# A Mamba layer on one core: the gate's silu moved behind the convolution's silu, under one table load

## Chip, cores, metric

One core of a Trainium2 chip. The metric is the device time of one execution in microseconds, the median of the runs.

## What is computed

The input is x of shape (16, 32, 256, 64), float32. It is normalized in groups, seen as 16 sequences of 2048 tokens with 256 channels, and goes through a Mamba block, two layer norms with a feed-forward part between them, and a last layer norm; the input is added at the end. The part around the change:

```
xz = x @ in_proj_w.T + in_proj_b
xi, z = split(xz, 2, axis=-1)
xc = causal_depthwise_conv(xi, conv_w, width 4) + conv_b
xi = silu(xc)
x_dbl = xi @ x_proj_w.T            # dt, B, C
delta = softplus(dt @ dt_proj_w.T + dt_proj_b)
h_t = exp(delta_t * A) * h_{t-1} + (delta_t * xi_t) * B_t     # 16 states per channel
y_t = sum over states of h_t * C_t
y = (y + xi * Dp) * silu(z)
out = y @ out_proj_w.T
```

## The kernel before

The 32768 tokens are cut into 64 chunks of 512 tokens, four chunks to a sequence. Channels lie on the partitions, the 512 inner channels in four blocks of 128. The work is a software pipeline with one period per chunk. A period has 64 steps, 16 states times four channel blocks, and each step holds one scan on VectorE (L1047) of chunk c. Beside the scan of chunk c the same period runs the **front** of chunk c+1 (projections, convolution, both silus, softplus), the **back** of chunk c-1 (skip, gate, output projection, first norm, feed-forward part), the **end** of chunk c-2 (last norms, residual) and, early, the transposes of the input of chunk c+2. Which piece of work is issued at which step is written out by hand in each engine's own list of steps; every engine works its list strictly in order, and the engines are tied by semaphores.

What belongs to one step of the scan:

- ScalarE computes the decay exp(delta * A) into one of two PSUM banks, one step ahead of the scan (`decay`, L748; NDA = 2, LEAD = 1).
- GpSimd computes delta * u * B (`times_b`, L880), up to seven steps ahead.
- VectorE scans (L1047).
- TensorE transposes the scanned state, one token tile per step (`turn_h`, L498).
- VectorE scales three of four tiles by C and adds them up (`add_state`, L1060, the first state L1057), five steps behind the scan. ScalarE scales the fourth tile (`scale_last_tile`, L757, the tile hs), which TensorE adds up (L506). TensorE's transposes wait for hs, since hs frees their bank.

ScalarE's list also holds what needs other function tables. Decays, copies and norms run under the table set with exp and ln. Three bursts per chunk load another set, run one ACTIVATE of 128 x 2048 and load the first set back: the convolution's silu at step 35 (`silu_u`, loads at L705 and L709, silu at L708), softplus at step 51 (loads at L738 and L741, function at L740), and the gate's silu at step 58 (`silu_z`, loads at L712 and L715, silu at L714). `silu_u` waits for the convolution's last tap and for the output projection of the chunk that used the buffer u before. `silu_z` waits for the four copies of z into sz (`keep_z`, L701, at steps 22, 24, 26 and 28).

Who waits for the silus: TensorE's x projection (L464, steps 38 to 41), which needs the first one of its chunk; GpSimd's products delta * u at step 63 (L867), the first one; VectorE's last tap of the next chunk, both; GpSimd's gate (L904, steps 21 to 25 of the next period), both. They count on one semaphore, silu_set, two per chunk.

TensorE's list from step 35 on: transposes for the last norm (L584, steps 35 and 37), x projection (L464, 38 to 41), delta's projection (L482, 43 to 49), first feed-forward product (L550, 48 to 55), second one (L563, with its bias L566 and residual L569, steps 56 to 63) and the transposes of the input (L444, steps 59 and 61). ScalarE's copies that follow from these (L721, L735, L787, L666) stand between the decays in its list.

The fronts run 64 times: that of the first chunk ahead of all scans, the other 63 in periods.

Of the kernel before, what the change touches and what calls it, by code (L numbers as in the profile page):

```python
# [48 lines left out]
LN_SET = "natural_log_exp_and_others"  # L49
SILU_SET = "silu_and_others"  # L50
# [19 lines left out]
def layer_kernel(nc, x, consts, win_t, bin_c, convw, convb, wx, wc, wdt, alog, dpar, wout, n1g, n1b,  # L70
# [10 lines left out]
    with ExitStack() as ctx:  # L81
# [100 lines left out]
        def wait(eng, s, c, per, n):  # L182

            i, k = c
            if isinstance(i, int):
                v = (2 * i + k) * per + n
                if v > 0:
                    eng.wait_ge(s, v)
            else:
                assert 2 * FIRST_LOOPED * per + k * per + n > 0  # L190
                eng.wait_ge(s, i * (2 * per) + (k * per + n))

        def after(c, d):
            return (c[0], c[1] + d)

        def par(c):
            return c[1] % 2
# [447 lines left out]
        def _(act):  # L645
# [29 lines left out]
            def set_context(c):  # L675

                wait(act, conv_step, c, JB * (KC - 1), 0)
                wait(act, tap_set, c, JB, 0)
                wait(act, xi_set, c, JB, 0)
                if at_start(c):  # L680
                    act.activation(xi[:, :, 0:KC - 1], ident[:, 0:JB * (KC - 1)].rearrange("p (j k) -> p j k", j=JB),
                                   ACT.Identity, scale=0.0).then_inc(ctx_set, 1)
                else:
                    act.activation(xi[:, :, 0:KC - 1], xi[:, :, T:T + KC - 1], ACT.Identity).then_inc(ctx_set, 1)

            def keep_xi(c, j):
                wait(act, front_mm, c, GF, G_XI + j + 1)
                wait(act, ctx_set, c, 1, 1)
                act.activation(xi[:, j, KC - 1:], bank("front", G_XI + j), ACT.Identity,  # L689
                               bias=b_in[:, j:j + 1]).then_inc(xi_set, 1)  # L690

            def last_tap(c, j):

                wait(act, xi_set, c, JB, j + 1)
                act.activation(bank("front", G_XI + j), xi[:, j, KC - 1:], ACT.Identity, scale=w_cv[:, j, KC - 1:KC],  # L695
                               bias=b_cv[:, j:j + 1]).then_inc(tap_set, 1)

            def keep_z(c, j):
                wait(act, front_mm, c, GF, G_Z + j + 1)
                wait(act, gated, after(c, -2), JB, j + 1)  # L700
                act.activation(sz[:, par(c), j, :], bank("front", G_Z + j), ACT.Identity,  # L701
                               bias=b_in[:, JB + j:JB + j + 1]).then_inc(z_set, 1)

            def silu_u(c):
                nc.scalar.preload_act_table_set(SILU_SET)  # L705
                wait(act, conv_step, c, JB * (KC - 1), JB * (KC - 1))
                wait(act, back_mm, after(c, -2), GB, K_N1T)
                act.activation(u[:, par(c), :, :], v[:, :, :], ACT.Silu).then_inc(silu_set, 1)  # L708
                nc.scalar.preload_act_table_set(LN_SET)  # L709

            def silu_z(c):
                nc.scalar.preload_act_table_set(SILU_SET)  # L712
                wait(act, z_set, c, JB, JB)
                act.activation(sz[:, par(c), :, :], sz[:, par(c), :, :], ACT.Silu).then_inc(silu_set, 1)  # L714
                nc.scalar.preload_act_table_set(LN_SET)  # L715

            def keep_xd(c):
                wait(act, front_mm, c, GF, G_XD + 1)
                wait(act, b_stored, c, 16, 0)
                wait(act, front_mm, c, GF, 0)  # L720
                act.activation(xd[0:96 + R, :], bank("front", G_XD)[0:96 + R, :], ACT.Identity  # L721
                               ).then_inc(xd_set, 1)

            def keep_c(c):
                wait(act, front_mm, c, GF, G_C + 1)
                wait(act, summed, after(c, -2), NS * QV, NS * QV)
                wait(act, scaled, after(c, -2), NS, NS)
                act.activation(cs[:, par(c), :, :], bank("front", G_C)[:, 0:Q * NS], ACT.Identity).then_inc(cs_set, 1)


            def keep_dt(c, j):
                wait(act, front_mm, c, GF, G_DT + j + 1)
                wait(act, da_set, after(c, -1), STEPS, 0)
                wait(act, du_set, after(c, -1), JB, 0)
                act.activation(delta[:, par(c), j, :], bank("front", G_DT + j), ACT.Identity).then_inc(dt_set, 1)  # L735

            def softplus(c):
                nc.scalar.preload_act_table_set(SOFTPLUS_SET)  # L738
                wait(act, dt_set, c, JB, JB)
                act.activation(delta[:, par(c), :, :], delta[:, par(c), :, :], ACT.Softplus).then_inc(sp_set, 1)  # L740
                nc.scalar.preload_act_table_set(LN_SET)  # L741
# [73 lines left out]
            def front_step(c, s):  # L815
                if s == 3: set_context(c)
                if s in (4, 10, 18, 20): keep_xi(c, (4, 10, 18, 20).index(s))
                if s in (5, 11, 19, 21): last_tap(c, (5, 11, 19, 21).index(s))
                if s in (22, 24, 26, 28): keep_z(c, (s - 22) // 2)
                if s == 35: silu_u(c)  # L820
                if s == 42: keep_xd(c)
                if s in (44, 46, 48, 50): keep_dt(c, (s - 44) // 2)
                if s == 51: softplus(c)
                if s == 53: keep_c(c)
                if s == 58: silu_z(c)

            def early_step(c, s):
                if s in (60, 62): scale_x(c, (s - 60) // 2)
# [3 lines left out]
            for s in range(STEPS):  # L832
                front_step((0, 0), s)
                early_step((0, 1), s)
# [3 lines left out]
            def period(c, parts):  # L838
                for s in range(STEPS):
                    if s + LEAD < STEPS and "scan" in parts: decay(c, s + LEAD)  # L840
                    if s + LEAD >= STEPS and "front" in parts: decay(after(c, 1), s + LEAD - STEPS)
                    n = (s - 9) // 4
                    if s % 4 == 1 and n >= 0 and "scan" in parts:
                        scale_last_tile(c, n)
                    if s % 4 == 1 and n < 0 and "back" in parts:
                        scale_last_tile(after(c, -1), NS + n)
                    if s == 8 and "back" in parts: keep_y(after(c, -1))
                    if s in (37, 39) and "scan" in parts: keep_xres(c, (s - 37) // 2)
                    if "end" in parts: end_step(after(c, -2), s, "front" not in parts)
                    if "back" in parts: back_step(after(c, -1), s)  # L850
                    if "front" in parts: front_step(after(c, 1), s)
                    if exists(after(c, 2)): early_step(after(c, 2), s)
# [339 lines left out]
```

## Time and profile before

| what | value |
|---|---|
| median of 3 runs | 8941.24 us (8940.46 to 8942.4) |
| the profiled execution | 8948.96 us, its span 8947.2 us |
| mean granted TensorE clock | 0.941 of full speed |
| ScalarE busy | 5727.5 us in 8532 instructions |

The profile is of one execution. PE is TensorE's matmul (PEld its weight load), DVE VectorE, ACT ScalarE, POOL GpSimd, SP SyncE. Times in a timeline count from the start of the span. A bracket at the end of a timeline row gives how long the engine sat idle before the instruction and what released it. Rows with x2 or more hold several neighbouring instructions of one kind. The ends of matmuls are modelled. The granted clock is a share of 2.4 GHz: 1.00 is that, 0.50 is 1.2 GHz.

### The profile page before, as it was taken

The page shows a single profiled execution, that of the slowest core. Times are in us where ns is not written, and L with a number is a line of the kernel's source. Part 1 is how long each engine was busy: PE and PEld are TensorE (multiplying, and loading weights), DVE is VectorE, ACT ScalarE, POOL GpSimd, SP SyncE. Part 2 cuts the span into 40 slices and gives each one's busy share as a digit, 9 for nine tenths or more (in the row PEclk, how much of TensorE's full clock was granted, in tenths as well). Part 3 has the DMA queues.
Part 4 walks back from the last instruction along what each step waited for, and adds up shares of the span by engine and source line. Part 5 has one row for each costly group of instructions (what it writes and reads, how often), then busy time and mean ns, then how long its engine had stood idle before and what let it go on. Part 6 is the DMA issues. An engine that isn't in the chain of part 4 may idle for free.

```text
span 8947.2 us, 108351 instructions
## 1 busy us (share of the span) xinstructions
PE 7033.3 (79%) x32552; PEld 4394.3 (49%) x32552; DVE 7982.4 (89%) x9948; ACT 5727.5 (64%) x8532; POOL 6922.9 (77%) x6468
## 2 busy tenths in 40 slices
PE   5777778878778788787877778787787887788786
PEld 4444445545445445444544445454454554445444
DVE  5998998998998998989989989989989989899896
ACT  1666666666666666666666666666666666666664
POOL 1787877877877877778877878878778777787776
PEclk7899999999999999999999999999999999999998
DMA  5111111111111111111111111111111111111111
GB/s 177 40 39 48 43 41 46 46 41 46 43 41 46 41 46 46 38 46 48 39 46 43 41 48 44 41 46 43 41 48 42 42 46 38 46 48 38 46 41 31
DMA packets 415259, 415.10 MB, mean 46 GB/s; under 512 B 280642, under 2 KB 347587, under 8 KB 414676
## 3 DMA queue, kind: packets, MB, share of 16 engines
q1 hardware_dynamic: 414676, 408.16, 14.9%
q8 instruction: 264, 4.33, 0.2%
q14 instruction: 319, 2.61, 0.1%
HBM read 372.45 MB, written 35.65 MB: 46 GB/s over the span
## 4 chain that ended last, share of the span: by engine, by line
PE 36%; DVE 27%; issue 20%; ACT 13%; POOL 3%; DVEq 1%; DMA 1%; SPq 0%; POOLq 0%; ACTq 0%
DVE h L1047 12%; PE ps L498 10%; DVE y L1060 8%; PE ps L563 4%; PE ps L506 4%; ACT ps L748 3%; PE ps L482 3%; PE ps L550 3%; ACT hs L757 3%; PE ps L530 3%; POOL dbu L880 2%; PE ps L464 2%; DVE ps L1034 2%; DVE st L1092 2%; PE ps L454 2%
## 5 line engine op out<-in xcount | busy, mean ns | idle before, releaser
L880 POOL TENSOR_TENSOR dbu<-du,bb 128x512 f32<-128x512 f32 x4096 | 5164.4, 1275 | 1380.3 <-DVE h L1047 1370.9
L1047 DVE TENSOR_TENSOR_SCAN h<-ps,carry,dbu 128x512 f32<-128x512 f32 x3072 | 3863.7, 1272 | 377.0 <-ACT ps L748 367.0
L498 PE MATMUL ps<-cst,h 128*128 128x128 f32 x16384 | 2723.0, 293 | 1743.3 <-ACT hs L757 1071.1
L748 ACT ACTIVATE ps<-delta,a_neg 128x512 f32<-128x512 f32 x4096 | 2805.8, 688 | 1841.3 <-DVE h L1047 1834.5
L498 PEld LDWEIGHTS ps<-cst,h 128*128 128x128 f32 x16384 | 1985.6, 149 | 3515.6 <-ACT hs L757 1508.5
L1060 DVE SCALAR_TENSOR_TENSOR y<-ps,cs,y 128x512 f32<-128x512 f32 x2880 | 2103.0, 730 | 232.7 <-PE ps L498 223.9
L1047 DVE TENSOR_TENSOR_SCAN h<-ps,dbu 128x512 f32<-128x512 f32 x1024 | 1225.1, 1211 | 166.9 <-ACT ps L748 165.5
L454 PE MATMUL ps<-xn,w_in 128*128 128x512 f32 x2048 | 1151.6, 647 | 8.2 <-DVE v L1034 6.3
L506 PE MATMUL ps<-hs,cst 128*128 128x512 f32 x2048 | 1057.9, 598 | 0.0
L757 ACT ACTIVATE hs<-ps,cs 128x512 f32<-128x512 f32 x1024 | 688.2, 672 | 11.4 <-PE ps L498 11.4
L550 PE MATMUL ps<-h,w_f 128*128 128x512 f32 x1024 | 567.7, 639 | 0.9 <-ACT h L782 0.9
L563 PE MATMUL ps<-w_f,ff 128*128 128x256 f32 x2048 | 533.5, 383 | 22.3 <-ACT ff L787 22.3
L530 PE MATMUL ps<-w_out,u 128*128 128x256 f32 x2048 | 527.7, 381 | 6.6 <-POOL u L904 6.6
L867 POOL TENSOR_TENSOR du<-delta,u 128x512 f32<-128x512 f32 x256 | 317.3, 1272 | 210.3 <-ACT delta L740 199.4
L454 PEld LDWEIGHTS ps<-xn,w_in 128*128 128x128 f32 x2048 | 353.7, 204 | 150.3 <-issue 99.8
L1034 DVE SCALAR_TENSOR_TENSOR ps<-xi,w_cv,ps 128x512 f32<-128x512 f32 x512 | 383.3, 749 | 49.3 <-ACT ps L695 14.3
L563 PEld LDWEIGHTS ps<-w_f,ff 128*128 128x128 f32 x2048 | 358.7, 190 | 125.9 <-issue 61.6
L530 PEld LDWEIGHTS ps<-w_out,u 128*128 128x128 f32 x2048 | 360.4, 191 | 94.2 <-issue 60.2
L888 POOL COPY carry<-h 128x4 f32<-128x4 f32 x768 | 145.9, 190 | 320.6 <-DVE h L1047 320.6
L787 ACT ACTIVATE ff<-ps,b_f 128x512 f32<-128x512 f32 x256 | 174.8, 683 | 301.3 <-PE ps L550 301.3
L689 ACT ACTIVATE xi<-ps,b_in 128x512 f32<-128x512 f32 x256 | 175.7, 686 | 244.1 <-PE ps L454 244.1
L904 POOL TENSOR_TENSOR u<-u,sz 128x512 f32<-128x512 f32 x256 | 326.6, 1276 | 0.0
(102 smaller groups left out, 7421.1 us busy)
## 6 DMA issues: line engine op xcount, KB each, us to landing
bb<-b_rows SPq DMA_DIRECT2D x512, 512.0 KB, 3.7
xt<-in_x SPq DMA_DIRECT2D x64, 512.0 KB, 4.1
xw<-in_x SPq DMA_DIRECT2D x128, 256.0 KB, 5.2
out<-xt SPq DMA_DIRECT2D x128, 256.0 KB, 3.5
u<-in_x SPq DMA_DIRECT2D x8, 2048.0 KB, 9.2
sz<-in_x SPq DMA_DIRECT2D x8, 2048.0 KB, 9.7
b_rows<-xd SPq DMA_DIRECT2D x64, 32.0 KB, 3.8
w_in<-in_win_t SPq DMA_DIRECT2D x1, 1024.0 KB
```

What stands on the lines that cost most here:

```text
L454: mm = pe.matmul(bank("front", g), w_in[:, f, j * P:(j + 1) * P], xn[:, par(c), f, :], start=(f == 0), stop=(f == FB - 1))
L498: mm = pe.transpose(turned_bank(n, q)[:, j * P:(j + 1) * P], state(c, n)[:, j, q * P:(q + 1) * P], ident)
L506: pe.matmul(ps[:, YS0, :], ident, hs[:, n % 2, :], start=(n == 0), stop=(n == NS - 1)).then_inc(y_summed, 1)
L530: pe.matmul(dst[:, r * DM:(r + 1) * DM], u[:, par(c), j, q * P:(q + 1) * P], w_out[:, j, :], start=(j == 0), stop=False)
L550: mm = pe.matmul(back_bank(K_FF1 + m), w_f1[:, f, m * P:(m + 1) * P], h1[:, f, :], start=(f == 0), stop=(f == FB - 1))
L563: pe.matmul(dst[:, r * DM:(r + 1) * DM], ff[:, m, q * P:(q + 1) * P], w_f2[:, m, :], start=(m == 0), stop=False)
L748: act.activation(decay_bank(s), delta[:, par(c), j, :], ACT.Exp, scale=a_neg[:, j, n:n + 1]).then_inc(da_set, 1)
L757: act.activation(hs[:, n % 2, :], turned_bank(n, Q - 1), ACT.Identity, scale=cs[:, par(c), Q - 1, n:n + 1]).then_inc(scaled, 1)
L880: pool.tensor_tensor(dbu[:, n % 2, j, :], du[:, j, :], bb[:, g % 2, r, :], ALU.mult).then_inc(dbu_set, 1)
L1034: dve.scalar_tensor_tensor(out=v[:, j, :] if k == 0 else acc, in0=xi[:, j, k:k + T], scalar=w_cv[:, j, k:k + 1], in1=acc, op0=ALU.mult, op ...
L1047: dve.tensor_tensor_scan(state(c, n)[:, j, :], decay_bank(s), dbu[:, n % 2, j, :], 0.0 if at_start(c) else carry[:, n, j:j + 1], ALU.mult, ...
L1060: dve.scalar_tensor_tensor(out=dst, in0=src, scalar=cn, in1=dst, op0=ALU.mult, op1=ALU.add).then_inc(summed, 1)
```

## The change

The two bursts for silu become one, at step 35: load of the silu set, the convolution's silu, the gate's silu, load of the exp and ln set. The gate's burst at step 58 and its two loads are gone. Nothing else differs.

```diff
--- before.py
+++ after.py
@@ -701,15 +701,11 @@
                 act.activation(sz[:, par(c), j, :], bank("front", G_Z + j), ACT.Identity,
                                bias=b_in[:, JB + j:JB + j + 1]).then_inc(z_set, 1)
 
-            def silu_u(c):
+            def silu(c):
                 nc.scalar.preload_act_table_set(SILU_SET)
                 wait(act, conv_step, c, JB * (KC - 1), JB * (KC - 1))
                 wait(act, back_mm, after(c, -2), GB, K_N1T)
                 act.activation(u[:, par(c), :, :], v[:, :, :], ACT.Silu).then_inc(silu_set, 1)
-                nc.scalar.preload_act_table_set(LN_SET)
-
-            def silu_z(c):
-                nc.scalar.preload_act_table_set(SILU_SET)
                 wait(act, z_set, c, JB, JB)
                 act.activation(sz[:, par(c), :, :], sz[:, par(c), :, :], ACT.Silu).then_inc(silu_set, 1)
                 nc.scalar.preload_act_table_set(LN_SET)
@@ -817,12 +813,11 @@
                 if s in (4, 10, 18, 20): keep_xi(c, (4, 10, 18, 20).index(s))
                 if s in (5, 11, 19, 21): last_tap(c, (5, 11, 19, 21).index(s))
                 if s in (22, 24, 26, 28): keep_z(c, (s - 22) // 2)
-                if s == 35: silu_u(c)
+                if s == 35: silu(c)
                 if s == 42: keep_xd(c)
                 if s in (44, 46, 48, 50): keep_dt(c, (s - 44) // 2)
                 if s == 51: softplus(c)
                 if s == 53: keep_c(c)
-                if s == 58: silu_z(c)
 
             def early_step(c, s):
                 if s in (60, 62): scale_x(c, (s - 60) // 2)
```

## Rows read from the trace of the kernel before

**Rows 1.** Page, part 1: busy us, share of the span, instructions.

```profile
PE 7033.3 (79%) x32552; PEld 4394.3 (49%) x32552; DVE 7982.4 (89%) x9948; ACT 5727.5 (64%) x8532; POOL 6922.9 (77%) x6468
```

**Rows 2.** Page, part 4: chain that ended last, by engine.

```profile
PE 36%; DVE 27%; issue 20%; ACT 13%; POOL 3%; DVEq 1%; DMA 1%; SPq 0%; POOLq 0%; ACTq 0%
```

**Rows 3.** ScalarE groups: busy, mean ns | idle before, releaser.

```profile
L748 ACT ACTIVATE ps<-delta,a_neg 128x512 f32<-128x512 f32 x4096 | 2805.8, 688 | 1841.3 <-DVE h L1047 1834.5
...
L712 ACT ACT_TABLE_LOAD x64 | 82.1, 1283 | 1.1
```

**Rows 4.** ScalarE timeline, convolution's burst: start us, us, instruction [idle].

```profile
4337.77 1.28 ACT L705 ACT_TABLE_LOAD   x1
4339.06 1.92 ACT L708 ACTIVATE u<-v 128x2048 f32<-128x2048 f32 x1
4341.00 1.28 ACT L709 ACT_TABLE_LOAD   x1
4342.30 0.69 ACT L748 ACTIVATE ps<-delta,a_neg 128x512 f32<-128x512 f32 x1
4342.92 0.76 ACT L801 ACTIVATE xt<-ps,ln_b,ln_g 128x512 f32<-128x512 f32 x1
```

**Rows 5.** VectorE timeline, the same burst.

```profile
4343.09 1.28 DVE L1047 TENSOR_TENSOR_SCAN h<-ps,carry,dbu 128x512 f32<-128x512 f32 x1 [1.33 <-ACT ps L748]
```

**Rows 6.** TensorE timeline, the same burst.

```profile
4344.93 0.66 PE L498 MATMUL ps<-cst,h 128*128 128x128 f32 x4 [3.84 <-ACT hs L757]
```

**Rows 7.** ScalarE timeline, gate's burst of that chunk.

```profile
4385.94 1.28 ACT L712 ACT_TABLE_LOAD   x1
...
4389.17 1.28 ACT L715 ACT_TABLE_LOAD   x1
4390.47 1.30 ACT L748 ACTIVATE ps<-delta,a_neg 128x512 f32<-128x512 f32 x2
```

**Rows 8.** VectorE timeline, gate's burst and behind it.

```profile
4391.29 2.46 DVE L1047 TENSOR_TENSOR_SCAN h<-ps,carry,dbu 128x512 f32<-128x512 f32 x2 [2.12 <-ACT ps L748]
...
4402.59 0.75 DVE L1060 SCALAR_TENSOR_TENSOR y<-ps,cs,y 128x512 f32<-128x512 f32 x1 [1.17 <-PE ps L498]
```

**Rows 9.** Windows: PE, PEld, DVE, ACT, POOL busy; PEclk, DMA, GB/s.

```profile
4384.21:4403.07 18.86, 18.65 (x104) 14.11 (x104) 14.68 (x17) 13.90 (x18) 15.23 (x14) 1.00 0.24 64
4403.07:4474.00 70.93, 53.63 (x237) 33.34 (x238) 69.87 (x91) 38.76 (x63) 57.78 (x49) 0.90 0.08 30
```

**Rows 10.** Windows behind the softplus burst, two chunks.

```profile
4104.94:4110.00 5.06, 5.06 (x23) 3.00 (x24) 5.06 (x7) 2.66 (x6) 3.92 (x5) 1.00 0.00 0
4376.80:4379.90 3.10, 3.08 (x9) 1.94 (x10) 3.10 (x4) 0.88 (x3) 2.19 (x2) 0.50 0.00 0
```

**Rows 11.** ScalarE timeline, table loads of three chunks.

```profile
4097.88 1.28 ACT L738 ACT_TABLE_LOAD   x1
...
4112.42 1.28 ACT L712 ACT_TABLE_LOAD   x1
...
4200.40 1.28 ACT L705 ACT_TABLE_LOAD   x1
...
4233.26 1.28 ACT L738 ACT_TABLE_LOAD   x1
...
4369.76 1.28 ACT L738 ACT_TABLE_LOAD   x1
```

**Rows 12.** Windows behind the convolution's burst, two chunks.

```profile
4210.00:4212.70 2.70, 2.59 (x6) 1.08 (x5) 2.70 (x4) 2.70 (x6) 2.63 (x3) 0.50 0.00 0
4346.00:4349.60 3.60, 3.32 (x12) 1.79 (x10) 3.60 (x5) 3.43 (x6) 3.44 (x6) 0.53 0.00 0
```

**Rows 13.** Timelines of ScalarE and GpSimd, first chunk.

```profile
201.07 1.28 ACT L712 ACT_TABLE_LOAD   x1
...
204.80 1.26 POOL L880 TENSOR_TENSOR dbu<-du,bb 128x512 f32<-128x512 f32 x1
```

**Rows 14.** VectorE timeline, first scan.

```profile
209.04 3.45 DVE L1047 TENSOR_TENSOR_SCAN h<-ps,dbu 128x512 f32<-128x512 f32 x3 [35.41 <-ACT ps L748]
```

## Prediction

> **What bounds the kernel now.** I started with the page's engine shares: VectorE is the busiest at 89%, then TensorE and GpSimd, and ScalarE, the engine that is edited, is at 64% [rows 1]. That would make VectorE the bound everywhere. The chain of waits says otherwise: TensorE's lines hold 36% of it, VectorE's 27%, ScalarE's 13% [rows 2]. So a chunk has stages with different bounds, and the edit moves work between two of them. The grouped lines say that ScalarE spent 1834.5 us waiting for scans before its decays, and that a table load takes 1283 ns [rows 3]. ScalarE matters where it is in one long burst and the scan has used up the one decay that it has in hand.
>
> Then I laid the three engines' timelines over one chunk (the one whose first burst starts at 4337.77; the others repeat it with small differences).
>
> The convolution's burst (step 35): the load starts at 4337.77, the silu at 4339.06, the second load at 4341.00, the next decay at 4342.30 [rows 4]. VectorE then sat idle for 1.33 us until that decay [rows 5]. TensorE, which needs the scaled tile that ScalarE makes a little later, sat idle for 3.84 us [rows 6]. All engines resume from ScalarE: nothing covers this burst.
>
> The gate's burst (step 58): load at 4385.94, second load at 4389.17, next decay at 4390.47 [rows 7]. VectorE lost 2.12 us to it [rows 8]. But in the stretch from 4384.21 to 4403.07, in which TensorE runs the second feed-forward product and the transposes, TensorE was busy for 18.65 of 18.86 us at a granted clock of 1.00, and VectorE for only 14.68; in the stretch behind it VectorE was busy for 69.87 of 70.93 [rows 9]. The hand-over shows in VectorE's timeline: at 4402.59 it had waited 1.17 us for TensorE's transposes [rows 8]. So in steps 56 to 63 TensorE is the bound, VectorE has 4.18 us to spare, and the stall of 2.12 is paid out of it.
>
> **The change, part by part.** Of 64 chunks, the first has its projections ahead of the scan; 63 run beside a scan and are counted here.
>
> *The gate's silu arrives at step 35.* Its inputs are ready: the last copy of the gate comes at step 28, seven steps earlier. It has no other wait, so no wait is added, and behind it on ScalarE's queue stand the load back and the decay that VectorE already waits for. Its length is that of the silu in front of it, 1.92 us; neighbouring ACTIVATEs overlap by some 0.08 (0.69 long, the next one 0.62 later) [rows 4], so the burst grows by 1.84. Bounds: 1.84 with the overlap, 1.94 if it has a silu's full spacing to what follows (4339.06 to 4341.00). I take 1.84, since two ACTIVATEs stand next to each other. VectorE and TensorE both already wait there, so all of it is on the path: **+1.84 per chunk**. TensorE's gap becomes about 5.7 us; the x projection (step 38) stands behind the transpose in TensorE's queue and can't fill it. No DMA moves, and SP's queue waits for neither silu.
>
> *The gate's burst leaves step 58, with its two loads.* 4390.47 less 4385.94 is 4.53 us of ScalarE [rows 7]; the stall of 2.12 on VectorE goes. Late next is TensorE, which was busy all through. What it can gain there is its idle time, 18.86 less 18.65, or 0.21 [rows 9]. Bounds: 0, and 2.12 if the scan set the pace after all. I take **-0.10**, the middle of what TensorE's row leaves, because that row is of the very stretch. The multiplication by the gate, on GpSimd, is at step 21 of the next period and waits for both silus: either place is early.
>
> A rule of the Trainium skill speaks for the edit: ScalarE: Activation LUTs, section Table sets: the hidden batching unit, says to batch activation calls by table set, and the section What ACT_TABLE_LOAD costs puts a switch at about 1.28 us of load and as much again of drain. The trace agrees on the load [rows 3] and shows no drain of that size beside it: by the rule two switches, some 5.3 us per chunk, would go (an estimate of that page's figures), by the rows the bursts' sum shrinks by the two loads, 2.6 us, of which the path sees nothing.
>
> *The clock.* After the softplus burst (step 51) TensorE's clock falls in some chunks: for the same work it was 0.50 at 4376.80 and 1.00 at 4104.94 [rows 10]. It was 0.50 in the other two of these four chunks in a row too, so three of four pay. The price is the distance from the softplus load to the gate's load: 16.18 us against 14.54, or 1.64 [rows 7, 11]. Which chunk pays is a matter of when the gap falls, and every later gap is shifted. From none to four of four can pay: -1.23 to +0.41 per chunk on average. Nothing in the rows picks one; I take 1.5 of four, the middle of none and today's three: **-0.61**. After the convolution's burst every chunk already has a low stretch [rows 12]; one of four has a longer one, and its way from that load to the softplus load is 32.86 us against 31.99 (4200.40 to 4233.26, and 4337.77 to 4369.76) [rows 4, 11, 12]. Bounds: all four like the longer, +0.65 per chunk, or none of it, -0.22. I take 0, since a gap that long does not occur before.
>
> *The first chunk.* There the gate's burst (4.53 us from 201.07 on) stands right before the first decay, which came so late that the first scan waited; its other input was ready when GpSimd's first product ended at 204.80 + 1.26 [rows 13]. The scan starts at 209.04 [rows 14]. Between 0 and 3.0 us go once; I take 3.
>
> *Sum.* 1.84 - 0.10 - 0.61 = 1.13 per chunk; 63 of them are 71.2; less 3 is **+68 us**. The profiled execution took 8948.96 us, 1.8 more than its span, so it would come to 9017; it stands 7.7 above the median of the runs, 8941.24, so the forecast is 8941.24 + 68 = **9009 us**.
>
> **The rivals.**
>
> *The scan sets the pace at step 58 too (not slower).* Place: VectorE's wait of 2.12. If TensorE's busy stretch has slack that the model of its ends hides, that wait comes back in full: 1.84 - 2.12 = -0.28, 63 times -17.6, with the first chunk's 3: 8920.6. It decides itself at 4402.59: if VectorE still waits for TensorE there, this rival is dead. For it: VectorE's stall is real, and 89% busy. Against it: 18.65 of 18.86. Chance 9%, half of it on either side of the limit for faster.
>
> *ScalarE's own load is what counts.* Then the two loads with their gaps, 2 x 1.30, go from the path, 63 times 2.60 or 164 us: 8777. This is the page's batching rule as a mechanism here. Against it: 1834.5 us of waits for the scan [rows 3]. Chance 2%.
>
> *The longer gap costs clock.* All four chunks pay after softplus (+0.41) and all have the longer stretch after the convolution (+0.65): 1.84 + 0.41 + 0.65 = 2.90, no gain at step 58, 63 times: +183, 9124. Chance of most of this 6%; a part of it (softplus alone, 2.25 per chunk, 9083 without the first chunk's 3) another 8%.
>
> *The change doesn't do what it says:* the loads stand in the trace one for one where the code asks for them, so two fewer per chunk it will be; under 1%.
>
> **How the numbers follow.** The mechanism of my forecast (path grows at step 35, nothing returns at 58) has about 88% with the clock's variants; the single number is the middle clock. Its low end: no chunk pays after softplus and TensorE's idle goes, 1.84 - 0.21 - 1.23 = 0.40, 25 us, which with the first chunk's 3 is 8963. Its high end for the softplus clock alone is 9083. For 8 in 10 I take **8965 to 9070**, leaving out the rival on the other side, the longer stretches, and the outermost clock. A measurement can tell some 0.2%, 18 us, from no change. Faster by that (below 8923): half of the first rival and the second, 6%. The same (to 8959): the other half and the lowest clock, 7%. Slower: 87%.
>
> **What would show it.** Right: four loads per chunk in place of six; VectorE's stall after the convolution's load near 3.2 us, TensorE's gap there near 5.7; no stall at step 58, and in its place VectorE waiting more in total for TensorE's transposes in steps 58 to 63, with TensorE busy end to end as before. The chunk's length grows by about 1.1 us, and the rest of it is read from the stretches at 0.50. Wrong: if VectorE runs through steps 58 to 63 without waiting for TensorE, the second term is -2.12; if TensorE's gap grows by clearly less than 1.84, something fills it that I did not see; if the softplus stretches at 0.50 are in all chunks or in none, the clock's term is off by up to 1 us per chunk.

## The result, and the profile after

The changed kernel takes 9030.65 us (median of 4 runs, 9006.15 to 9040.44) against 8941.82 us for the one before (4 runs, one more than in the table ahead): a ratio of 1.0094, 95% interval 1.0081 to 1.0107, so 0.9% slower. The forecast was 9009, in a range of 8965 to 9070. The profiled execution took 9031.77 us, its span is 9030.0.

ScalarE does less and the kernel takes longer. The page's engine shares and its chain by engine answer to [rows 1, 2]:

```profile
PE 6988.7 (77%) x32552; PEld 4360.7 (48%) x32552; DVE 7981.6 (88%) x9948; ACT 5559.1 (62%) x8404; POOL 6920.8 (77%) x6468
...
PE 35%; DVE 27%; issue 20%; ACT 14%; POOL 2%; DMA 1%; DVEq 1%; SPq 0%; POOLq 0%; ACTq 0%
```

ScalarE issued 128 instructions fewer, two table loads for each of 64 chunks, and was busy for 168 us less. Its share of the chain rose from 13 to 14%.

ScalarE's timeline of the common burst at step 35, in one chunk, answers to [rows 4]:

```profile
3809.21 1.28 ACT L705 ACT_TABLE_LOAD   x1
3810.50 1.92 ACT L708 ACTIVATE u<-v 128x2048 f32<-128x2048 f32 x1
3812.33 1.89 ACT L710 ACTIVATE sz<-sz 128x2048 f32<-128x2048 f32 x1
3814.24 1.28 ACT L711 ACT_TABLE_LOAD   x1
3815.53 0.69 ACT L744 ACTIVATE ps<-delta,a_neg 128x512 f32<-128x512 f32 x1
```

From the first load to the next decay it is 6.32 us, where it was 4.53 (4342.30 less 4337.77). VectorE's and then TensorE's timeline at that burst, the answers to [rows 5, 6]:

```profile
3816.32 1.28 DVE L1042 TENSOR_TENSOR_SCAN h<-ps,carry,dbu 128x512 f32<-128x512 f32 x1 [3.12 <-ACT ps L744]
```

```profile
3818.16 1.12 PE L498 MATMUL ps<-cst,h 128*128 128x128 f32 x4 [5.63 <-ACT hs L753]
```

VectorE's wait went from 1.33 to 3.12 us and TensorE's from 3.84 to 5.63: both by 1.79, the whole growth of the burst.

In steps 56 to 63, which the gate's burst has left, VectorE's timeline (its waits alone) answers to [rows 8], and the windows of the same stretch and of the rest of the chunk to [rows 9]:

```profile
3864.91 0.75 DVE L1055 SCALAR_TENSOR_TENSOR y<-ps,cs,y 128x512 f32<-128x512 f32 x1 [1.92 <-PE ps L498]
...
3874.05 0.75 DVE L1055 SCALAR_TENSOR_TENSOR y<-ps,cs,y 128x512 f32<-128x512 f32 x1 [1.17 <-PE ps L498]
```

```profile
3855.66:3874.53 18.87, 18.66 (x104) 14.12 (x104) 15.38 (x18) 9.50 (x15) 16.83 (x16) 1.00 0.30 84
3874.53:3945.38 70.85, 49.63 (x238) 30.26 (x239) 70.06 (x92) 39.21 (x64) 58.08 (x49) 1.00 0.09 30
```

The stall of 2.12 us for a decay is gone; in its place VectorE waits 1.92 us for TensorE's transposes, and the hand-over behind it is the same 1.17 us as before. TensorE is busy for 18.66 of 18.87 us, where it was 18.65 of 18.86. ScalarE's load there fell from 13.90 to 9.50, and the stretch is not a hundredth shorter. Over the whole span the pages' groups of these sums, before and after, give VectorE's wait for TensorE's transposes as 329.0 us where it was 223.9:

```profile
L1060 DVE SCALAR_TENSOR_TENSOR y<-ps,cs,y 128x512 f32<-128x512 f32 x2880 | 2103.0, 730 | 232.7 <-PE ps L498 223.9
L1055 DVE SCALAR_TENSOR_TENSOR y<-ps,cs,y 128x512 f32<-128x512 f32 x2880 | 2104.9, 731 | 342.6 <-PE ps L498 329.0
```

### The profile page after: what moved, and what is told of

The parts are those of the page before. It is cut to its first block, busy times and chain, and to the rows that moved or that the text cites. A ratio compares the mean times of both kernels' runs of the same rounds, so it can differ in the third digit from the quotient of the medians.

```text
span 9030.0 us, 108223 instructions
## 1 busy us (share of the span) xinstructions
PE 6988.7 (77%) x32552; PEld 4360.7 (48%) x32552; DVE 7981.6 (88%) x9948; ACT 5559.1 (62%) x8404; POOL 6920.8 (77%) x6468
## 4 chain that ended last, share of the span: by engine, by line
PE 35%; DVE 27%; issue 20%; ACT 14%; POOL 2%; DMA 1%; DVEq 1%; SPq 0%; POOLq 0%; ACTq 0%
DVE h L1042 12%; PE ps L498 10%; DVE y L1055 8%; PE ps L563 4%; PE ps L506 4%; ACT ps L744 4%; PE ps L482 3%; ACT hs L753 3%; PE ps L550 3%; PE ps L530 2%; PE ps L464 2%; DVE ps L1029 2%; PE ps L454 2%; DVE y L1052 1%; DVE st L1087 1%
## 5 line engine op out<-in xcount | busy, mean ns | idle before, releaser
L498 PEld LDWEIGHTS ps<-cst,h 128*128 128x128 f32 x16384 | 1959.2, 148 | 3636.7 <-ACT hs L753 1648.7
L1055 DVE SCALAR_TENSOR_TENSOR y<-ps,cs,y 128x512 f32<-128x512 f32 x2880 | 2104.9, 731 | 342.6 <-PE ps L498 329.0
L454 PE MATMUL ps<-xn,w_in 128*128 128x512 f32 x2048 | 1122.4, 632 | 7.8 <-DVE v L1029 5.9
L506 PE MATMUL ps<-hs,cst 128*128 128x512 f32 x2048 | 1077.8, 609 | 0.0
L563 PE MATMUL ps<-w_f,ff 128*128 128x256 f32 x2048 | 533.4, 383 | 22.3 <-ACT ff L783 22.3
L563 PEld LDWEIGHTS ps<-w_f,ff 128*128 128x128 f32 x2048 | 358.7, 190 | 126.0 <-issue 61.6
L506 PEld LDWEIGHTS ps<-hs,cst 128*128 128x128 f32 x2048 | 320.9, 198 | 0.7 <-ACT hs L753 0.7
```

The lines of the kernel that those rows point to most:

```text
L454: mm = pe.matmul(bank("front", g), w_in[:, f, j * P:(j + 1) * P], xn[:, par(c), f, :], start=(f == 0), stop=(f == FB - 1))
L498: mm = pe.transpose(turned_bank(n, q)[:, j * P:(j + 1) * P], state(c, n)[:, j, q * P:(q + 1) * P], ident)
L506: pe.matmul(ps[:, YS0, :], ident, hs[:, n % 2, :], start=(n == 0), stop=(n == NS - 1)).then_inc(y_summed, 1)
L563: pe.matmul(dst[:, r * DM:(r + 1) * DM], ff[:, m, q * P:(q + 1) * P], w_f2[:, m, :], start=(m == 0), stop=False)
L1055: dve.scalar_tensor_tensor(out=dst, in0=src, scalar=cn, in1=dst, op0=ALU.mult, op1=ALU.add).then_inc(summed, 1)
```

## The experiments

Each chunk can be cut at events that all kernels share: the load ahead of the convolution's silu (step 35), the first matmul of the first feed-forward product (step 48), the starts of the first and the last timeline row of the second one's products with its weights (L563 before and after; steps 56 and 63), and the next chunk's load. The table has the mean lengths in us over the 4th to the 62nd chunk, from each kernel's timelines; the experiments below refer to it.

| kernel | median us | 35 to 48 | 48 to 56 | 56 to 63 | 63 to next 35 | chunk |
|---|---|---|---|---|---|---|
| before | 8941.8 | 26.89 | 19.28 | 16.44 | 73.06 | 135.67 |
| changed | 9030.7 | 28.97 | 18.80 | 16.44 | 72.97 | 137.18 |
| e1: no gate's silu | 8938.4 | 26.95 | 19.28 | 16.44 | 73.06 | 135.72 |
| e2: convolution's silu twice | 9054.3 | 29.09 | 18.89 | 16.45 | 72.97 | 137.40 |
| e3: own loads at 35 | 9266.2 | 31.90 | 19.54 | 16.44 | 72.98 | 140.86 |
| e4: more loads at 58 | 9155.8 | 27.29 | 19.26 | 19.59 | 72.95 | 139.08 |
| e5: merged, softplus at 57 | 8887.3 | 29.61 | 15.34 | 16.57 | 73.23 | 134.74 |
| e6: softplus at 57, gate at 61 | 8883.3 | 27.47 | 15.33 | 16.55 | 75.28 | 134.63 |
| e7: softplus at 57, gate at 53 | 8992.3 | 27.57 | 17.64 | 18.03 | 73.16 | 136.40 |
| e8: convolution's silu at 33 | 9259.1 | 34.44 | 19.19 | 16.44 | 70.69 | 140.76 |
| e9: merged at 33, softplus at 57 | 9096.7 | 35.45 | 15.34 | 16.56 | 70.86 | 138.21 |
| changed, once more | 9062.3 (one run) | 29.25 | 19.13 | 16.44 | 72.95 | 137.76 |

In e8 and e9 the first load comes two steps earlier, so some 2.4 us (73.06 less 70.69) go from the last stretch to the first.

### The removal alone

```diff
             def silu_z(c):
-                nc.scalar.preload_act_table_set(SILU_SET)
                 wait(act, z_set, c, JB, JB)
-                act.activation(sz[:, par(c), :, :], sz[:, par(c), :, :], ACT.Silu).then_inc(silu_set, 1)
-                nc.scalar.preload_act_table_set(LN_SET)
+                act.activation(sz[:, par(c), 0, 0:1], sz[:, par(c), 0, 0:1], ACT.Identity).then_inc(silu_set, 1)
```

> Kernel before with the gate's silu and its two table loads left out (a copy of one element per partition stands in for it, at step 58), so the output lacks silu(z). It is the removal of the change without its addition. Stage theory (steps 56 to 63 go at TensorE's pace, the burst at 58 is hidden): VectorE's stall of 2.12 us there goes, its waits for TensorE grow by about as much, the second feed-forward product still takes 16.44 us from its first to its last matmul, and the time stays at 8942, within 15 us. Scan's-pace theory (each VectorE stall counts): 63 x 2.12 = 134 us less, 8808. Clock theory (the change acts through a longer TensorE gap at step 35): also no change here, since that gap stays at 3.8 us.

Measured: 8938.36 us (10 runs), ratio 0.9996, interval 0.9987 to 1.0005. Windows of steps 56 to 63 and VectorE's timeline there:

```profile
4376.22:4395.08 18.86, 18.66 (x104) 14.12 (x104) 14.80 (x17) 9.62 (x16) 15.21 (x14) 1.00 0.24 62
```

```profile
4385.47 0.75 DVE L1058 SCALAR_TENSOR_TENSOR y<-ps,cs,y 128x512 f32<-128x512 f32 x1 [1.92 <-PE ps L498]
```

4.53 us of ScalarE per chunk taken out altogether, and nothing comes back. The scan's-pace theory, which wanted 8808, has fallen: the stall of 2.12 us was VectorE's spare time, and becomes a wait of 1.92 us for TensorE.

### The addition alone

```diff
             def silu_u(c):
...
+                act.activation(u[:, par(c), :, :], v[:, :, :], ACT.Silu).then_inc(first_silu, 1)
+                wait(act, first_silu, c, 1, 1)
                 act.activation(u[:, par(c), :, :], v[:, :, :], ACT.Silu).then_inc(silu_set, 1)
```

> Kernel before with the convolution's silu done twice in its burst at step 35 (the second after the first is done); the gate's burst stays at 58. It is the addition of the change without its removal. Stage theory: the burst grows by 1.92 to 2.1 us, VectorE's stall from 1.33 to about 3.3 and TensorE's gap from 3.83 to about 5.8; the time is that of the changed kernel, 9031, within 45 us for the clock and the slightly longer burst (8990 to 9075). Scan's-pace theory: the changed kernel also got 2.12 us back at step 58, which this one does not: 9031 + 134 = 9165. If the addition were hidden: 8942.

Measured: 9054.26 us, ratio 1.0124, interval 1.0107 to 1.0141. TensorE's timeline at step 35 and VectorE's at step 58:

```profile
4395.71 1.12 PE L499 MATMUL ps<-cst,h 128*128 128x128 f32 x4 [5.78 <-ACT hs L760]
```

```profile
4440.22 2.46 DVE L1050 TENSOR_TENSOR_SCAN h<-ps,carry,dbu 128x512 f32<-128x512 f32 x2 [2.11 <-ACT ps L751]
```

TensorE's gap is 5.78 us, a little over the changed kernel's 5.63 (the second silu here starts after the first has ended), the stall of 2.11 at step 58 is still there, and the chunk is 1.73 longer than before. With the first experiment this splits the change: the addition makes all of the loss, the removal gives nothing. The addition alone costs 112 us, some 23 more than the change: the longer gap, 0.15 us per chunk, is some 9 of them, and the rest was not worked out.

### Table loads where nothing covers them

```diff
-                if s == 35: silu_u(c)
+                if s == 35:
+                    silu_u(c)
+                    silu_z(c)
...
-                if s == 58: silu_z(c)
```

> The changed kernel with the gate's silu under its own two table loads, directly behind the convolution's burst at step 35 (six loads per chunk as before). Stage theory: at step 35 nothing covers ScalarE, so the two loads cost their full 2.6 us: TensorE's gap there 5.62 + 2.6 = 8.2, the time 9031 + 63 x 2.6 = 9195, within 50 for the clock. Theory that table loads are hidden wherever they stand: 9031, within 25.

Measured: 9266.15 us, ratio 1.036, interval 1.0345 to 1.0375. TensorE's timeline at step 35:

```profile
4496.56 1.11 PE L498 MATMUL ps<-cst,h 128*128 128x128 f32 x4 [8.34 <-ACT hs L757]
```

The gap is 8.34 us where 8.2 were expected, so the two loads with their gaps cost 2.71 us on the path, in full. The time misses the expected 9195 by 71 us, 21 more than was allowed for the clock. By the table the chunk is 3.68 longer than the changed kernel's; 2.71 are the gap, 0.74 lie in steps 48 to 56, where a low clock decides between lengths. So sharing a load does pay, in the place where the load is on the path. The change shares it there, but first brought the burst there.

### How much cover step 58 has

```diff
             def silu_z(c):
+                nc.scalar.preload_act_table_set(SILU_SET)
+                nc.scalar.preload_act_table_set(LN_SET)
                 nc.scalar.preload_act_table_set(SILU_SET)
```

> Kernel before with two more table loads in the gate's burst at step 58 (the silu set, the exp and ln set, then as before), which makes that burst 7.1 us long in place of 4.53. Stage theory: of VectorE's 4.18 us to spare in that stretch 2.12 are used, so 2.06 are left for the 2.57: 0 to 0.6 us per chunk reach the path, 8942 to 8980. Scan's-pace theory: 63 x 2.57 = 162 us more, 9104.

Measured: 9155.80 us, ratio 1.0237, interval 1.0222 to 1.0252: my theory missed by 176 us. The scan's-pace theory, which the first experiment had ruled out, missed by 52. VectorE's timeline, TensorE's, and the window of steps 56 to 63:

```profile
4486.15 2.46 DVE L1049 TENSOR_TENSOR_SCAN h<-ps,carry,dbu 128x512 f32<-128x512 f32 x2 [4.69 <-ACT ps L750]
```

```profile
4488.82 0.66 PE L498 MATMUL ps<-cst,h 128*128 128x128 f32 x4 [1.62 <-ACT hs L759]
```

```profile
4476.50:4498.53 22.03, 20.33 (x104) 15.58 (x104) 14.79 (x17) 16.49 (x20) 15.28 (x15) 0.92 0.20 54
```

Steps 56 to 63 grew by 3.15 us for 2.57 us of loads. The cover is not what VectorE has to spare over the whole stretch: TensorE has to wait as soon as the scaled tile hs, which stands behind the burst in ScalarE's list, is later than its own list gets there. It waited 1.62 us for it, so some 0.95 of the 2.57 were covered. The other 1.5 us of the growth have no wait: the granted clock of the stretch was 0.92 in place of 1.00, with its low part behind this wait, and TensorE's busy time rose from 18.65 to 20.33 for the same 104 matmul instructions. The gate's burst of 4.53 us had stood within about a microsecond of the end of its cover.

### Into the covered stretch: softplus

Of the three bursts two were exposed. These two kernels use the finding in the other direction: first the changed kernel with softplus in the place that the gate has left,

```diff
-                if s == 51: softplus(c)
+                if s == 57: softplus(c)
```

> The changed kernel with the softplus burst moved from step 51 to step 57, into the stretch that goes at TensorE's pace and which the gate's burst has left. Stage theory: at 51 ScalarE holds up TensorE for 2.89 us and VectorE for 3.92 us, at 57 a burst of 4.5 us is hidden as the gate's was at 58; the 2.89 us go from the path, 63 x 2.89 = 182, and some of the low clock behind them: 9031 - 182 = 8849, down to 8790. That beats both kernels. Against it: GpSimd's products need softplus, and with only six steps left they may come late for the first scans of the next period; then up to 3 us per chunk come back, 8849 + 190 = 9039. Theory that a burst costs the same wherever it stands: 9031.

then the kernel before with both in the stretch:

```diff
-                if s == 51: softplus(c)
+                if s == 57: softplus(c)
...
-                if s == 58: silu_z(c)
+                if s == 61: silu_z(c)
```

> The kernel before with the softplus burst moved from step 51 to 57 and the gate's from 58 to 61, so that both stand in the stretch at TensorE's pace and only the convolution's is left outside. Stage theory, if both are hidden: 63 x 2.89 = 182 us less than before and up to 63 x 1.2 = 76 more for the clock behind softplus: 8942 - 182 = 8760, down to 8684. If the stretch covers only one burst of 4.5 us (with two more loads at 58 its cover was used up after about 1 us), the second costs 2 to 4 us per chunk: 8760 + 126 to 252 = 8886 to 9012. Theory that a burst costs the same wherever it stands: 8942.

Measured: 8887.28 us for the first (ratio to before 0.9938, interval 0.9922 to 0.9955) and 8883.25 for the second (0.9933, 0.9919 to 0.9948). Both beat both kernels. Windows of steps 48 to 56 and 56 to 63 of the first:

```profile
4337.01:4352.34 15.33, 14.39 (x60) 7.13 (x58) 14.46 (x16) 9.72 (x18) 10.23 (x10) 1.00 0.13 40
4352.34:4371.34 19.00, 18.69 (x104) 14.10 (x104) 14.77 (x18) 14.20 (x18) 14.48 (x14) 1.00 0.22 51
```

Steps 48 to 56 shrink by 3.46 us against the changed kernel and the burst's new place costs 0.13: it is hidden. GpSimd was not late: VectorE waits for its products twice in the whole execution, for 35.1 us, of which 34.7 lie ahead of the very first scan. The time is 38 us above the expected 8849; by the table 0.64 us per chunk came back in steps 35 to 48 and 0.26 in the last stretch. VectorE's timeline of the second kernel has the price of step 61:

```profile
4361.47 1.28 DVE L1047 TENSOR_TENSOR_SCAN h<-ps,carry,dbu 128x512 f32<-128x512 f32 x1 [2.35 <-ACT ps L748]
```

There the burst reaches into the next period, which goes at VectorE's pace, and the last stretch is 2.22 us longer than before: with the bursts at 57 and 61 the covered stretch holds one of them, the case with the forecast of 8886 to 9012, which the time misses by 3. Other pairs of steps were not tried. So one of the two silus is on the path, either way at about 2 us, and the kernels come out alike.

### Where else the bursts could stand

```diff
-                if s == 51: softplus(c)
+                if s == 57: softplus(c)
...
-                if s == 58: silu_z(c)
+                if s == 53: silu_z(c)
```

> The kernel before with softplus moved from step 51 to 57 and the gate's burst from 58 to 53, directly behind the fourth tile that ScalarE scales for TensorE at that step. If it is this order that hides a burst (TensorE does not need ScalarE's next scaled tile until four steps later), the gate's burst costs at most VectorE's stall less what VectorE has to spare in steps 48 to 55: there the first feed-forward product spans 15.3 us without a burst and VectorE's eight scans and six sums take some 13.1, so a stall of 4 costs about 2 per chunk; 8883 less up to 20, or about the same as with the gate at 61. If all that counts is that a burst lies in the second feed-forward stretch, this burst costs what softplus did at 51, 2.89 us or more: 8941 to 8990.

Measured: 8992.34 us, ratio 1.0053, interval 1.0038 to 1.0068, 2 us above the 8941 to 8990 of the other theory; the idea that the order behind the scaled tile hides a burst has fallen. TensorE's timeline there:

```profile
4398.99 0.63 PE L498 MATMUL ps<-cst,h 128*128 128x128 f32 x4 [2.49 <-DVE y L1060]
```

Here it waits not for hs but for VectorE, which waits for the decays behind the burst. Steps 48 to 56 are 2.31 us longer than without a burst and steps 56 to 63 another 1.48.

```diff
-                if s == 35: silu_u(c)
+                if s == 33: silu_u(c)
```

> The kernel before with the convolution's burst at step 33 in place of 35, right behind the scaled tile of that step, so that TensorE does not meet the burst before the tile of step 37. If the stage behind it (36 to 47) goes at TensorE's pace, its gap of 3.83 us shrinks to VectorE's stall of some 2.5 and 1.3 us per chunk go: 8942 - 82 = 8860. If it goes at VectorE's pace, its stall grows from 1.33 to about 2.3, since the statistics that lay beside the burst at 35 no longer do: 8942 + 60 = 9000.

And the changed kernel with both moves:

```diff
-                if s == 35: silu(c)
+                if s == 33: silu(c)
...
-                if s == 51: softplus(c)
+                if s == 57: softplus(c)
```

> The changed kernel with the common burst at step 33 in place of 35 and softplus at 57 in place of 51. It has the signs of the two others: 8887 (softplus at 57 with the common burst at 35) less 82 if TensorE sets the pace behind the burst, 8805; plus 60 if VectorE does, 8947.

Measured: 9259.09 us for the first of these (ratio 1.035, interval 1.0333 to 1.0368) and 9096.66 for the second (1.0169, 1.0154 to 1.0185): both far outside of what either theory allowed, and so neither was tested. ScalarE's timeline shows the wait that I had left out:

```profile
4334.93 1.28 ACT L705 ACT_TABLE_LOAD   x1
4338.58 1.91 ACT L708 ACTIVATE u<-v 128x2048 f32<-128x2048 f32 x1 [2.37 <-PE ps L534]
4340.51 1.28 ACT L709 ACT_TABLE_LOAD   x1
```

The silu writes a buffer u that the output projection of an earlier chunk still reads up to step 34. At 33 ScalarE holds the decays back while it waits 2.37 us for that product, and VectorE stands for 5.37. At step 35 the silu starts right behind its load [rows 4], without this wait; step 34 was not tried.

### The spread of the changed kernel

The changed kernel as it is, profiled once more.

> The changed kernel once more, for its profile alone. In the first profile four chunks in a row took 546.13 us together in most of the run, and two times the pattern broke off for some chunks with more time at the low clock. Clock theory of the spread: the same lengths come back chunk for chunk outside the breaks, the second feed-forward product takes 16.44 us everywhere, and the time lies between 8994 (no break) and 9041 by the number of breaks. If the spread has another source, the lengths outside the breaks differ.

Its four timed runs lie up to 34 us apart, those of the kernel before within 5 (within 14 over all of its runs here). The profiled execution took 9062.34 us, 21 above the end of the expected span. Chunk for chunk, though, it has the lengths of the first profile: 134.77, 139.24, 135.94 and 136.16, together 546.11 us, come back all through both, and in both they are broken by series of chunks with more time at the low clock. In the first profile two such series of eight chunks each take 17.1 us more than twice 546.1; the second has more of them. Steps 56 to 63 are 16.44 in both. Windows of the first profile, in one chunk of such a series: behind the common burst, and later ahead of the first feed-forward product.

```profile
4503.60:4509.00 5.40, 2.41 (x12) 2.42 (x12) 4.25 (x5) 4.43 (x8) 2.72 (x4) 0.56 0.00 0
4519.80:4525.50 5.70, 4.85 (x18) 2.77 (x17) 5.03 (x6) 3.64 (x7) 4.69 (x4) 0.63 0.09 31
```

A second low stretch stands there that the regular chunks do not have. The granted clock of the whole execution goes with the time: 0.946 at 9006 us, 0.944 at 9030 and 9032, 0.943 at 9040, 0.942 at 9062. Lengths and clock tie the spread to the low stretches; why a series begins in one run and not in another was not tried.

## Why the prediction was right, point by point

**The burst grows at step 35 (+1.84 taken).** VectorE's wait grew by 1.79 and TensorE's by 1.79 in the chunk shown; over the 4th to the 62nd chunk VectorE's mean went from 1.39 to 3.19 and TensorE's from 3.82 to 5.61. Right, with the overlap of neighbouring ACTIVATEs as taken (3810.50 to 3812.33 is 1.83).

**Nothing comes back at step 58 (-0.10 taken).** 16.44 us before and after, so 0.00. Right, and the reason was the one given; the row that decided was the window in which TensorE is busy end to end, and not VectorE's stall. What the prediction had on the size of that cover, 4.18 us of VectorE's time, was the wrong measure of it: e4 found the end of it after about 0.95 us more. For this change it made no difference.

**The clock behind softplus (-0.61 taken).** 48 to 56 went from 19.28 to 18.80, -0.47. Of 59 chunks 44 had the longer form before (over 18.5 us) and 24 after, so the three of four became 1.6 of four, where 1.5 was taken. That this was so near is luck: the rows left anything from none to four, and the second profile of the changed kernel has 32 of 59.

**The clock behind the convolution's burst (0 taken).** The first stretch grew by 2.08 us, of which the gap is 1.79: +0.29, within the bounds of -0.22 and +0.65. This is the term that was mis-sized. The clock records bear it out: the longer low stretch behind this burst stands in 15 of 59 chunks before and in 49 after, and from 35 to 48 TensorE is at the low level for 6.7 us per chunk, where it was 4.3. With -0.09 in the last stretch the chunk grew by 1.51, not by 1.13.

**The first chunk (-3 taken).** The first scan came 30.27 us after the first load, where it had been 31.90: -1.63. VectorE's row says what stopped it:

```profile
200.94 7.35 DVE L1042 TENSOR_TENSOR_SCAN h<-ps,dbu 128x512 f32<-128x512 f32 x6 [33.78 <-POOL dbu L875]
```

It was GpSimd's first product, as the bound had it, but that product is tied to softplus, which started 1.3 us later behind the first load, with the longer burst ahead of it. (The gate's burst did not stand right before the first decay, as the prediction says: two scalings of the next input, from 205.59 on, lay between. In the changed kernel the decay behind them started at 199.84, before that product was ready.)

**The sum.** 63 x 1.51 less 1.6 is 93.5 us; the medians differ by 88.8. Between the two profiled executions, 82.8 apart, the loads of the 2nd and the 64th chunk account for 90.0 of it; ahead of that the first load came at 170.67 in place of 177.14, 6.5 us earlier and before anything that the change touches (in the kernels here it comes between 168.2 and 177.1).

**The rivals.** The scan's pace at step 58 fell by the sign it was given: VectorE still waits 1.17 us for TensorE at the hand-over. ScalarE's own load fell with it: 168 us less of ScalarE, and a longer kernel. Of the longer gap's clock rival a part came true, 0.29 of 0.65.

By the Trainium skill's page ScalarE: Activation LUTs, section Table sets: the hidden batching unit, the change is what its rule asks for, activation calls batched by table set. In this kernel the measurement decides against it: four loads per chunk are slower than six. The Trainium skill's price of a load, in that page's section What ACT_TABLE_LOAD costs, agrees with the trace (1.28 us), and e3 shows that loads do cost that where they are on the path (2.71 us for two, with their gaps).

## What to carry to other kernels

Before merging two bursts of an in-order engine to save a switch between them, find out in which stage each stands: a burst in a stretch that another engine fills is free up to a limit, and moving it next to one that everybody waits for pays all that it adds there, here 1.79 us for the silu, though its two loads are saved. The row to trust for that is the window of the stretch with the engine that is busy end to end, and not the stall of the engine beside it, which may be its spare time; a run without the burst settles it (e1). How far such cover reaches is set by the first thing that the busy engine needs from behind the burst, straight (e4) or through another engine (e7).

## What was not expected of the hardware

Behind a wait of 1.62 us on TensorE inside a full stretch its clock fell to the low level, the granted clock of the stretch was 0.92, and that cost nearly as much again as the wait (e4: 3.15 us for 2.57 of loads, of which 0.95 were covered). Behind the same gap of 2.9 us at softplus the clock was low in 44 of 59 chunks of one kernel and in 24 or 32 of 59 of another, and in none where the gap was gone (e5, e6); what picks the chunks was not worked out. And the changed kernel's time goes with it from run to run, 9006 to 9062 us, while the kernel before stays within 8938 to 8952.
